# A GRU step whose gate sums are written into PSUM instead of SBUF, with one pair of ScalarE instructions exchanged

**Profile.** The page is one execution under the profiler, slowest core; times in us unless marked ns, Lnnn a source line. Parts: engine busy times, 40 slices in busy tenths (PEclk is TensorE's granted clock), DMA queues, the critical chain, the costliest instruction groups (busy, mean ns, idle before and its releaser), DMA issues.

```text
span 5341.3 us, 325031 instructions
## 1 busy us (share of the span) xinstructions
PE 5093.8 (95%) x128234; PEld 4238.2 (79%) x128235; DVE 2851.6 (53%) x13953; ACT 2171.7 (41%) x15422; POOL 956.0 (18%) x5221
## 2 busy tenths in 40 slices
PE   6669999999999999999999999999999999999989
PEld 4555559999999999999999999999999645555654
DVE  6652235555555555555555555555555443455551
ACT  0110015555555555555555555555555301221110
POOL 1230002222222222222222222222222100000000
PEclk7559999999999999999999999999999999999999
DMA  1002220000000000000000000000000100000011
GB/s 58 0 9 90 79 87 0 0 0 0 0 0 0 0 0 0 0 0 0 0 0 0 0 0 0 0 0 0 0 0 0 54 2 16 34 34 32 21 45 46
DMA packets 28930, 81.07 MB, mean 15 GB/s; under 512 B 1594, under 2 KB 1834, under 8 KB 28858
## 3 DMA queue, kind: packets, MB, share of 16 engines
q1 hardware_dynamic: 28858, 80.03, 4.0%
HBM read 58.08 MB, written 21.95 MB: 15 GB/s over the span
## 4 chain that ended last, share of the span: by engine, by line
issue 57%; PE 21%; POOL 13%; POOLq 3%; DVE 3%; DVEq 2%; ACT 0%; DMA 0%; SPq 0%; ACTq 0%
PE psum L563 8%; POOL upd_add L329 7%; POOL r L330 6%; PE psum L575 4%; PE psum L367 3%; POOLq L330 2%; PE psum L549 2%; PE psum L377 2%; PE psum L639 1%; PE psum L424 1%; DVE r L873 1%; DVEq L868 1%; POOLq L323 1%; DVE r L872 1%; DVEq L866 1%
## 5 line engine op out<-in xcount | busy, mean ns | idle before, releaser
L498 PE MATMUL psum<-h,r 128*128 128x32 f16 x80000 | 3109.0, 184 | 44.3 <-ACT psum L699 4.9
L498 PEld LDWEIGHTS psum<-h,r 128*128 128x128 f16 x80000 | 2539.7, 96 | 192.6 <-DVE h L1017 64.9
L498 PE MATMUL psum<-h,hn 128*128 128x32 f16 x40000 | 1776.1, 177 | 0.0
L498 PEld LDWEIGHTS psum<-h,hn 128*128 128x128 f16 x40000 | 1395.5, 96 | 0.0
L997 DVE TENSOR_TENSOR_SCAN sum_rz<-mul_rz,psum 128x6 f32<-128x6 f32 x5000 | 834.1, 167 | 693.0 <-PE psum L498 630.5
L713 ACT ACTIVATE mul_n<-sum_rz 128x2 f32<-128x2 f32 x2500 | 515.8, 206 | 1331.2 <-DVE sum_rz L997 1331.1
L699 ACT COPY psum<-big 128x2 f32 (+1 forms) x7506 | 1022.8, 158 | 0.0
L329 POOL TENSOR_TENSOR upd_add<-upd,signs 128x4 f32<-128x4 f32 x2500 | 505.2, 202 | 2763.9 <-DVE upd L1011 2763.9
L1011 DVE TENSOR_TENSOR_SCAN upd<-upd_mul,upd_add 128x14 f32<-128x14 f32 x2500 | 467.8, 187 | 544.7 <-ACT upd_mul L718 395.7
L722 ACT ACTIVATE upd_add<-sum_n 128x2 f32<-128x2 f32 x2500 | 517.1, 207 | 157.8
L718 ACT ACTIVATE upd_mul<-sum_rz 128x2 f32<-128x2 f32 x2500 | 508.2, 203 | 14.0 <-DVE sum_rz L997 0.2
(11 more groups left out here) (233 smaller groups left out, 2614.4 us busy)
## 6 DMA issues: line engine op xcount, KB each, us to landing
ws<-in_Wl SPq DMA_DIRECT2D x9, 1024.0 KB, 5.3
ws<-in_Wr SPq DMA_DIRECT2D x9, 1024.0 KB, 8.4
edge_counts<-adj SPq DMA_DIRECT2D x2, 3051.8 KB
edge_weights<-big SPq DMA_DIRECT2D x1, 6103.5 KB
adj_rows<-big SPq DMA_DIRECT2D x1, 6103.5 KB
adj<-adj_rows SPq DMA_DIRECT2D x1, 6103.5 KB
big<-edge_counts SPq DMA_DIRECT2D x1, 6103.5 KB
adj<-edge_weights SPq DMA_DIRECT2D x1, 6103.5 KB
```

The lines of the kernel that those rows point to most:

```text
L498: m = mm(psum[:, 4 * c + g, 0:8 * COPIES].rearrange("p (r a) -> p r a", a=8)[:, :, at:at + 2], whh16[g][:, part, 2 * kc + k, (2 * c + j) * ...
```

**Old kernel.**

| what | value |
|---|---|
| median of 3 runs | 5340.0 us (5339.82 to 5340.93) |
| profiled execution's own time | 5343.3 us |
| its span | 5341.3 us |
| first and last gate scan of the loop | 781.2 us, 4204.2 us |
| TensorE clock granted at 2600 to 2700 us | 1.00 of full speed |
| weight loads busy in those 100 us | 94.60 us |
| L713, the sigmoid of r, 2500 times | 206 ns each |
| L722, the tanh of n, 2500 times | 207 ns each |
| L699, the copy into PSUM, 7500 times | 158 ns each |
| half 1 at 2600 us: scan of n, scan of z begin | 2601.82, 2601.96 us |
| half 1: tanh of n, copy of n's columns, sigmoid of z begin | 2602.02, 2602.13, 2602.22 us |
| half 1: state scan, split of the state begin | 2602.45, 2602.67 us |

**Task.**

```python
pre_i = x_seq @ W_ih.T + b_ih
def step(h, pi):
    ph = h @ W_hh.T + b_hh
    r = sigmoid(pi[:H] + ph[:H])
    z = sigmoid(pi[H:2*H] + ph[H:2*H])
    n = tanh(pi[2*H:] + r * ph[2*H:])
    h_new = (1.0 - z) * n + z * h
    return (h_new, h_new)          # H = 512, 1250 steps
```

**Change tried.** The scans of r, z and n write their result behind the product columns of the same PSUM bank (column 8 * COPIES = 128 onward) instead of into an SBUF tile, and ScalarE reads it from there. In half 1 ScalarE runs the sigmoid of z ahead of the copy of n's columns instead of behind it. The semaphore `gru_putz1` goes; `gru_put1` now counts three copies a step, in the order r, n, z, and TensorE waits for each by its count.

```diff
-        sum_rz = sb("sum_rz", [P, 2, 2, 6])
-        sum_n = sb("sum_n", [P, 2, 8])
+        sum_rz = [[psum[:, 4 * c + g, 8 * COPIES:8 * COPIES + 6] for g in range(2)] for c in range(2)]
+        sum_n = [psum[:, 4 * c + 2, 8 * COPIES:8 * COPIES + 8] for c in range(2)]
...
-                    pe.wait_ge(s("gru_put1"), t + 1)
+                    pe.wait_ge(s("gru_put1"), 3 * t + 1)
                     gru_gate(u, 1, 0, 0)
+                    pe.wait_ge(s("gru_put1"), 3 * t + 2)
                     gru_gate(u, 1, 0, 2, every[:2])
...
-                    pe.wait_ge(s("gru_putz1"), t + 1)
+                    pe.wait_ge(s("gru_put1"), 3 * t + 3)
                     gru_gate(u, 1, 0, 1)
...
-                        nc.scalar.activation(mul_n[:, c, 3:8:4], sum_rz[:, c, 0, 2:6:3], ACT.Sigmoid).then_inc(s(f"gru_r{c}"), 1)
+                        nc.scalar.activation(mul_n[:, c, 3:8:4], sum_rz[c][0][:, 2:6:3], ACT.Sigmoid).then_inc(s(f"gru_r{c}"), 1)
...
-                        nc.scalar.activation(upd_mul[:, c, 2:14:7], sum_rz[:, c, 1, 2:6:3], ACT.Sigmoid).then_inc(s(f"gru_z{c}"), 1)
+                        nc.scalar.activation(upd_mul[:, c, 2:14:7], sum_rz[c][1][:, 2:6:3], ACT.Sigmoid).then_inc(s(f"gru_z{c}"), 1)
...
-                        nc.scalar.activation(upd_add[:, c, 0:14:7], sum_n[:, c, 3:8:4], ACT.Tanh).then_inc(s(f"gru_n{c}"), 1)
+                        nc.scalar.activation(upd_add[:, c, 0:14:7], sum_n[c][:, 3:8:4], ACT.Tanh).then_inc(s(f"gru_n{c}"), 1)
...
-                    put(t + 1, 1, 0)
+                    put(t + 1, 1, 0).then_inc(s("gru_put1"), 1)
                     gate_n(1)
+                    gate_z(1)
                     put(t + 1, 1, 2).then_inc(s("gru_put1"), 1)
-                    gate_z(1)
-                    put(t + 1, 1, 1).then_inc(s("gru_putz1"), 1)
+                    put(t + 1, 1, 1).then_inc(s("gru_put1"), 1)
...
-                v.tensor_tensor_scan(sum_rz[:, c, g], mul_rz[:], psum[:, 4 * c + g, 0:6], 0.0, ALU.mult, ALU.add).then_inc(s(f"gru_{'rz'[g]}_sum{c}"), 1)
+                v.tensor_tensor_scan(sum_rz[c][g], mul_rz[:], psum[:, 4 * c + g, 0:6], 0.0, ALU.mult, ALU.add).then_inc(s(f"gru_{'rz'[g]}_sum{c}"), 1)
...
-                v.tensor_tensor_scan(sum_n[:, c], mul_n[:, c], psum[:, 4 * c + 2, 0:8], 0.0, ALU.mult, ALU.add).then_inc(s(f"gru_n_sum{c}"), 1)
+                v.tensor_tensor_scan(sum_n[c], mul_n[:, c], psum[:, 4 * c + 2, 0:8], 0.0, ALU.mult, ALU.add).then_inc(s(f"gru_n_sum{c}"), 1)
```

More of the change, by code:

```diff
@@ L249, in _ @@
             for c in range(2):
-                sp.wait_ge(s(f"gru_put{c}"), N + 1)
-            sp.wait_ge(s("gru_putz1"), N + 1)
+                sp.wait_ge(s(f"gru_put{c}"), (N + 1) * (1, 3)[c])
             sp.dma_start(l1_bias, io["l1_b1"].partition_broadcast(P)).then_inc(s("l1b1_in"), 16)
@@ L526, in _ @@
                 pe.wait_ge(s(f"gru_kept{c}"), N + 2)
-                pe.wait_ge(s(f"gru_put{c}"), N + 1)
-            pe.wait_ge(s("gru_putz1"), N + 1)
+                pe.wait_ge(s(f"gru_put{c}"), (N + 1) * (1, 3)[c])
             pe.wait_ge(s("wfc_in"), 16)
@@ L703, in _ @@
             put(0, 0, 2).then_inc(s("gru_put0"), 1)
-            put(0, 1, 0)
-            put(0, 1, 2).then_inc(s("gru_put1"), 1)
-            put(0, 1, 1).then_inc(s("gru_putz1"), 1)
+            for g in (0, 2, 1):
+                put(0, 1, g).then_inc(s("gru_put1"), 1)
             with act.Fori(0, N // 2) as i:
```

**Estimate beforehand.** Half 0's chain was taken to bound the 1250 GRU steps: 2 x 30 ns from functions plus 2 x 5 from scans, 70 ns at best, 60 more soberly; 65 ns x 1250 = 81 us, so 5260 us, range 5225 to 5300.

**Outcome.** About level: a run takes 0.48% less time than it did.

| | kernel before | kernel after |
|---|---|---|
| median of 5 runs | 5340.93 us (5339.82 to 5343.85) | 5315.41 us (5311.67 to 5319.90) |
| ratio, 95% interval | | 0.9952, 0.9939 to 0.9966 |
| profiled execution's own time; its span | 5343.3; 5341.3 us | 5317.74; 5315.7 us |
| one GRU step, mean over the loop | 2739.5 ns | 2717.0 ns |

The steps alone give 1250 x (2739.5 - 2717.0) = 28.1 us; the medians differ by 25.5 us. The forecast was 5260 us, in a range of 5225 to 5300. The clock granted to TensorE was 1.00 of full speed at 2600 to 2700 us in both traces, so the steps did not differ by it.

What follows compares the result with a forecast made beforehand.

Steps and rivals of the forecast that it cites:

- That a function reads faster from PSUM: ScalarE in half 0 of the GRU step: sigmoid and tanh each about 30 ns shorter with input in PSUM.
- That the two scans lose nothing: VectorE's two scans in half 0, writing to PSUM: no loss, perhaps 5 ns gained each.
- The way to a slower kernel that the forecast named: VectorE's scans, sharing PSUM with ScalarE and TensorE, take some 60 ns longer each: 5415 us; slower by over 0.2%, chance 0.07.
- What closes that loop is half 0: products of r done, scan, sigmoid, scan of n, tanh: GRU step: half 0's chain sets its length, so cuts in two scans and two functions shorten it, up to 0.15 us.
- 65 ns a step: Gain per GRU step from half 0's two functions and two scans, between 60 and 70 ns; 81 us over 1250 steps.
- That half 1 stays hidden: Half 1 of the GRU step: its state moves some 0.09 us forward with the exchange, staying just hidden behind half 0.

**Why the direction was right and the size three times too large.**

**The main cause of the gain is the tanh of n in half 0, 33 ns shorter because ScalarE reads its input from PSUM.** It went from 207 to 174 ns, the scan ahead of it from 170 to 178 ns. The net 25 ns are, within 3 ns of small shifts in the hand-overs, the 22.5 ns by which the step shrank (2739.5 to 2717.0 ns); 1250 steps make 28 us. Two runs show it: with only the sums of n put back into SBUF the kernel took 5347.5 us, beside 5341.7 us for the old kernel (ratio 1.0009, 95% interval 0.9999 to 1.0019), no gain left; with only the sums of n moved into PSUM in the old kernel it took 5318.7 us, 0.9950 times the time before, all of the gain within the interval.

**That a function reads faster from PSUM: right.** The forecast took 30 ns from a larger copy out of PSUM and a cast out of SBUF, 34 ns apart; all three functions measured 30 to 33 ns less. That two different instructions gave nearly this number may be luck in part. The Trainium skill ("VectorE: DVE Perf Modes", Specifications) says that ScalarE sits closer to PSUM and VectorE closer to SBUF. The functions (207 to 174 ns) and the scans (167 to 175 ns) here agree with that; the copy of two columns on VectorE, 5 ns shorter into PSUM, does not.

**That the two scans lose nothing: wrong, a term of the sum.** They were given 0 to 5 ns of gain each, from a copy of two columns that took 164 ns into PSUM and 169 ns into SBUF. Each scan took 8 ns more. The way to a slower kernel that the forecast named, 60 ns more per scan, was a figure without a row behind it and did not come about.

**The step that failed: "What closes that loop is half 0: products of r done, scan, sigmoid, scan of n, tanh".** The forecast put the scan and the sigmoid of r on the path, and counted about half of its 65 ns a step there. But the scan of n needs the n products too. TensorE runs half 0's products in the order r, z, n, and the last n product starts 425 ns behind the last r product (from -231 to 194 ns, counted from the scan of r). The wait for them is what ends last: it is met at 412 ns and the scan of n begins at 476 ns, before and after, while the sigmoid of r had ended at 406 and 382 ns. The stretch looked like a chain of handovers because in the kernel before the sigmoid ended only 6 ns ahead of that wait. The delays behind the two differ, though: where the sigmoid does come last, the scan of n follows its end by 32 ns, so at 406 ns it would have let the scan begin at 438, 38 ns before the n products did. With only the sums of r put back into SBUF the sigmoid was 32 ns longer again and the kernel took 5315.7 us, the same as with them in PSUM. And with four z products left out ahead of the n products, the sigmoid came last, and then where r's sums lie did count: 5239.2 us in PSUM, 5263.7 us in SBUF, where the old kernel took 5351.1 us.

A sum for n alone would have been 33 - 8 = 25 ns a step, 31 us, 5309 us. The forecast's 65 ns gave 81 us. Its range ended at 5300 us, which is 32 ns a step, so it had no room for a path on which one function alone counts.

**That half 1 stays hidden: right, but the exchange was not needed for it.** Half 1's split, the subtraction that gives TensorE its new state, began 2072 ns after the scan of r before and 2003 after, 69 ns sooner where the forecast had some 90; the first load that needs it follows at 2301 and 2279 ns, and in half 0 a load begins some 216 ns after the split began. So there were about 13 ns to spare before and 60 after. With n's columns copied ahead of the sigmoid of z again the split began at 2020 ns and the kernel took 5314.5 us, no slower. The old kernel with only the sums of n in PSUM had its split at 2055 ns, about 8 ns to spare, and lost nothing either. With a step 65 ns shorter, as forecast, it might have been needed; that was not tried.

**Not settled:** the span of the profiled execution fell by 25.6 us and the steps by 28 us. The rest, 2.5 us, lies outside the GRU loop, which the change does not touch, and is less than the spread of the runs after (5311.7 to 5319.9 us). What one execution spends outside the loop varied from 1909 to 1927 us over the eight traces; why is open.

**What to carry to other kernels.**

Where an instruction waits for two producers, find out which comes last before counting what a faster one of them gives: compare the delay behind each producer's last instruction with the delay of an instruction that waits for that producer alone. Here the end of the sigmoid and the wait for the products were 6 ns apart, so that the nearer-looking one took the credit, and a chain read backwards by one neighbour at a time promised almost three times the gain. A table of mean offsets within one step, taken from the trace of before, would have shown that the scan of n stood 425 ns of products behind the last r product whatever the sigmoid did.

**What was not expected of the hardware.**

- A scan of six or eight columns took 8 ns longer when its output lay in PSUM (175 against 167 ns, 178 against 170 ns), while its PSUM input was the same in both; a copy of two columns took 5 ns less into PSUM than into SBUF. The sign differs by instruction; only two copies of each kind ran.
- With two semaphores ahead of one VectorE instruction, one wait stood in the queue by itself. When its semaphore came last, the scan began 282 ns behind the start of the last product, against 231 ns for scans with one wait: 51 ns more.
- The Trainium skill ("ScalarE: Activation LUTs", What ACT_TABLE_LOAD costs) gives 186 ns plus 0.833 ns a column for a function with immediate scale and bias; an estimate from that page is 188 ns for two columns. The rows here show 203 to 207 ns with the input in SBUF and 173 or 174 ns with it in PSUM; they decide.
